# A mixture-of-experts block behind cross-attention: VectorE's order written out, and the last tiles turned on TensorE

### What does this kernel compute?

```python
# x [8,256,256], ctx [8,256,256], masks, W_k, W_o [256,256]; 8 experts, top 2, hidden 512
k = ctx @ W_k.T + b_k
p = softmax(layernorm(x) @ k^T + log(cell_mask) + log(seq_mask))
x = x + (p @ ctx) @ W_o.T + b_o
xf = layernorm(x)                                     # [2048, 256]
xn = layernorm(xf) * ln_scale + ln_bias
probs = softmax(xn @ gate_w.T)
w = the two largest of probs, divided by (their sum + 1e-5)
out = swiglu(xf, sWg, sWu, sWd)                       # shared expert, all rows
for e in range(8):
    out = out + w[:, e] * swiglu(xf, Wg[e], Wu[e], Wd[e])
return x + out                    # swiglu(x, g, u, d) = (silu(x @ g) * (x @ u)) @ d
```

### What was edited?

The first 11 shared tiles now stand before all expert tiles and five behind them (before: 10, two between the first expert tiles, and four). Down products follow four tiles later and stand between gate and up. The norms of the last two attention batches go as one group. VectorE's order in the first seven tiles is written out step by step. For the front shared tiles TensorE adds the residual (a product of x1 with a scaled identity), and ScalarE evicts the sum. The last three tiles' h is transposed by TensorE. The one-hot lanes are two wide operations, and their codes are multiplied into the tile side. The order of the weight chunks and their stage buffers is changed with it. The core of the diff:

```diff
-ATTN_CHUNKS = {2: 0, 4: 1, 6: 2, 7: 3}
+ATTN_CHUNKS = {2: 0, 4: 1, 5: 2, 6: 3}
 POOL_CHUNKS = 4
-SEQ = (0, 1, 2, 3, 4, 6, 7, 5, 9, 10, 8, 12, 13, 15, 16, 11, 18, 19, 21, 22, 14, 24, 25, 17, 20, 23, 26)
-STAGE_OF = [k % 2 for k in range(4)] + [4 + k for k in range(6)] + [0, 1, 2, 3] + [4, 5, 6, 7] + [k % 4 for k in range(9)]
-LATE_WEIGHTS = 18
-ORDER = ([("s", s) for s in range(10)] + [("e", 0), ("s", 10), ("e", 1), ("s", 11)]
-         + [("e", i) for i in range(2, ET)] + [("s", s) for s in range(12, T)])
+SEQ = (0, 1, 2, 3, 4, 6, 7, 9, 10, 12, 13, 15, 16, 5, 18, 19, 8, 21, 22, 11, 24, 25, 14, 17, 20, 23, 26)
+STAGE_OF = ([k % 2 for k in range(4)] + [4 + k for k in range(6)] + [0, 1, 2, 3] + [4, 5, 6] + [k % 4 for k in range(8)]
+            + [0, 1])
+LATE_WEIGHTS = 17
+ORDER = [("s", s) for s in range(11)] + [("e", i) for i in range(ET)] + [("s", s) for s in range(11, T)]
...
-LAG = 3
+LAG = 4
 TWO_OUT = 12
 DOWNS = {n: (n - LAG,) for n in range(LAG, LAST + 1)}
-DOWNS.update({LAST + 1: (LAST - 2, LAST - 1), LAST + 2: (LAST,), LAST + 3: (LAST + 1,), LAST + 4: (LAST + 2,)})
-COMBINED = {LAST + 4: range(0, 4)}
-LAST_COMBINED = 4
+DOWNS.update({LAST + 1: (LAST - 3, LAST - 2), LAST + 2: (LAST - 1, LAST), FT - 2: (LAST + 1,), FT - 1: (LAST + 2, LAST + 3)})
+PE_TURNS = (FT - 3, FT - 2, FT - 1)
+COMBINED = {FT - 2: range(0, 5)}
+LAST_COMBINED = 5
...
+def in_front(n):
+
+    return kind(n) == "s" and n < LAST
...
             def h_out(n):
+                if n in PE_TURNS:
+                    act.wait_ge(th_done, n - FT + 4)
+                    act.wait_ge(d_done, n - 2)
+                    act.activation(h_t[n % 3][:, 0, :, :].rearrange("p j t -> p (j t)"), bank[2 * (n % 3)][:, :], ACT.Copy
+                                   ).then_inc(hhi_ready, 1)
+                    return
...
+            def x1_out(s, n):
+                act.wait_ge(d_done, n + 1)
+                act.activation(x1[:, s, :], down_out(n), ACT.Copy, scale=1.0 / (SH * SW)).then_inc(ys_added, 1)
+
             def results(n):
 
                 for m in DOWNS.get(n, ()):
                     if kind(m) == "e":
                         y_out(expert_of(m))
+                    if in_front(m):
+                        x1_out(ORDER[m][1], m)
 
             def tile(n):
 
                 silu(n)
                 for k in SPLITS.get(n, ())[:1]:
                     split_hi(k)
-                h_out(n)
                 results(n)
+                if n - 1 in PE_TURNS:
+                    h_out(n - 1)
+                if n not in PE_TURNS:
+                    h_out(n)
                 for k in SPLITS.get(n, ())[1:]:
                     split_hi(k)
...
             p_out(B - 1)
-            rough_rstd(B + 2, 0, 2)
+            rough_rstd(B + 2, 0, 4)
             xf_hi(B - 2)
-            rough_rstd(B + 3, 0, 2)
             third_root()
             xf_hi(B - 1)
             act.preload_act_table(ACT.Silu)
             for n in range(FT):
                 tile(n)
-                if n == 6:
+                if n == 8:
                     exponents()
+            h_out(FT - 1)
...
+
...
+            def row_stats(c, a):
+
+                dve.wait_ge(x1_ready, c + 1)
+                alone(dve, dve_passed)
+                for t in range(QT):
+                    i = dve.bn_stats(stats[:, a + t, :], x1[:, c * QT + t, :])
+                return i
+
+            def last_norms():
+
+                n, v, rs = B + 2, ve[:, :], rstd[0][:, :]
+                add_context(B - 2)
+                row_stats(B - 2, 0)
+                xf_lo(B - 3)
+                add_context(B - 1)
+                row_stats(B - 1, QT).then_inc(stats_ready, 1)
+                dve.wait_ge(stats_ready, n)
+                alone(dve, dve_passed)
+                for s in range(2 * QT):
+                    i = dve.bn_aggr(mv[:, s, :], stats[:, s, :])
+                i.then_inc(mv_ready, 1)
+                dve.wait_ge(mv_ready, n)
+                dve.tensor_scalar(v, mv[:, :, 1], LN_EPS, None, ALU.add).then_inc(ve_ready, 1)
+                dve.wait_ge(r0_ready, n)
+                newton(r0[:, :], v, r2[:, :], rs, nt_ready, 3 * (n - 1))
+                dve.tensor_tensor(vr[:, :], mv[:, :, 1], rs, ALU.mult).then_inc(vr_ready, 1)
+                for c in (B - 2, B - 1):
+                    for t in range(QT):
+                        a = (c - B + 2) * QT + t
+                        i = dve.tensor_scalar(rows_of(c)[:, t, :], x1[:, c * QT + t, :], mv[:, a, 0:1], rstd[0][:, a:a + 1],
+                                              ALU.subtract, ALU.mult)
+                    i.then_inc(xf_ready, 1)
+                    if c == B - 2:
+                        dve.wait_ge(vr_ready, B - 1)
+                        dve.tensor_tensor(var3[:, T - 2 * QT:], vr[:, :], rs, ALU.mult).then_inc(var3_ready, 1)
+                        third_norm()
+                xf_lo(B - 2)
+                xf_lo(B - 1)
...
             def h_mul(n):
 
                 dve.wait_ge(u_done, n + 1)
                 dve.wait_ge(act_ready, n + 1)
-                at_least(dve, hlo_ready, n)
+                if n - 1 in PE_TURNS:
+                    dve.wait_ge(th_done, n - FT + 3)
+                else:
+                    at_least(dve, hlo_ready, n)
                 dve.scalar_tensor_tensor(h, bank[2 * (n % 3) + 1][:, :], SH / (SX * SW), g_act[n % 2], ALU.mult, ALU.mult
                                          ).then_inc(h_ready, 1)
 
             def h_low(n):
                 dve.wait_ge(hhi_ready, n + 1)
+                if n in PE_TURNS:
+                    dve.tensor_tensor(h_t[n % 3][:, 1, :, :].rearrange("p j t -> p (j t)"), bank[2 * (n % 3)][:, :],
+                                      h_t[n % 3][:, 0, :, :].rearrange("p j t -> p (j t)"), ALU.subtract).then_inc(hlo_ready, 1)
+                    return
                 dve.wait_ge(h_ready, n + 1)
                 dve.tensor_tensor(h_parts[n % 2][:, I:2 * I], h, h_parts[n % 2][:, 0:I], ALU.subtract).then_inc(hlo_ready, 1)
...
-                dve.tensor_tensor(hot_tile[:, :, :], over_slots(tile_i[:, :], TOP_K * T), over_lanes(pos_hi[:, :], ET),
+                then(dve.tensor_tensor(hot_tile[:, :, :], over_slots(tile_i[:, :], TOP_K * T), over_lanes(pos_hi[:, :], ET),
+                                       ALU.is_equal))
+                dve.tensor_tensor(hot_tile[:, :, :], hot_tile[:, :, :],
+                                  over_lanes(code[:, :, :].rearrange("p k t -> p (k t)"), ET), ALU.mult
+                                  ).then_inc(hot_ready, 1)
+
+            def hot_lanes(k):
+
+                some = slice(k * T, (k + 1) * T)
+                dve.tensor_tensor(hot_lane[:, some, :], over_slots(lane[:, :], T), over_lanes(pos_lo[:, some], P),
                                   ALU.is_equal).then_inc(hot_ready, 1)
-
-            def hot_lanes(some):
-
-                flat_code = code[:, :, :].rearrange("p k t -> p (k t)")
-                for j in some:
-                    i = dve.tensor_scalar(hot_lane[:, j, :], lane[:, :], pos_lo[:, j:j + 1], flat_code[:, j:j + 1],
-                                          ALU.is_equal, ALU.mult)
-                i.then_inc(hot_ready, 1)
...
-            first_parts = {4: logits, 5: choices, 7: positions}
-            parts = {6: places, 7: hot_tiles, FIRST + 1: weights_and_tiles}
-
             def tile(n):
                 h_mul(n)
-                if n in first_parts:
-                    first_parts[n]()
                 for k in SPLITS.get(n, ())[:1]:
                     split_lo(k)
-                h_low(n)
+                if n - 1 in PE_TURNS:
+                    h_low(n - 1)
+                if n not in PE_TURNS:
+                    h_low(n)
                 for m in DOWNS.get(n, ()):
-                    if kind(m) == "s":
+                    if kind(m) == "s" and not in_front(m):
                         y_shared(ORDER[m][1], m)
-                if n in parts:
-                    parts[n]()
-                if n == 7:
-                    for q in range(2):
-                        dve.wait_ge(rows_stored[q], 16 * B // 2)
-                    hot_lanes(range(TOP_K * T))
-                if n == 8:
-                    slots()
+                if n == FIRST + 1:
+                    weights_and_tiles()
                 for k in SPLITS.get(n, ())[1:]:
                     split_lo(k)
                 for t in COMBINED.get(n, ()):
                     add_results(t)
 
-            invert_sums(B - 1, (B - 1) % 2)
-            norms(B + 3, B - 1, None, 0, before_roots=lambda: xf_lo(B - 2), before_xf=third_norm)
-            xf_lo(B - 1)
-            for n in range(FT):
+            last_norms()
+            row_scales()
+            h_mul(0)
+            h_low(0)
+            h_mul(1)
+            logits()
+            h_low(1)
+            first_choice()
+            h_mul(2)
+            second_choice()
+            h_low(2)
+            h_mul(3)
+            places()
+            h_low(3)
```

(135 more changed lines are left out.)

### Where does the old version spend its time?

How to read it: one execution, slowest core, us unless ns; L and a number is a source line. 1 busy time by engine, 2 the same in 40 slices (tenths; PEclk the granted TensorE clock), 3 DMA queues, 4 the chain that set the end, 5 groups by cost and what they waited for, 6 DMA issues and landing times.

```text
span 353.8 us, 5845 instructions
## 1 busy us (share of the span) xinstructions
PE 294.7 (83%) x1757; PEld 189.2 (53%) x1757; DVE 213.6 (60%) x481; ACT 148.5 (42%) x290; POOL 139.8 (40%) x137
## 2 busy tenths in 40 slices
PE   3889689889879809597899999999899999999803
PEld 2668478775345506263456555555466556556501
DVE  2678989997548796398886533324233333333497
ACT  2457175835532702363886434324334343443200
POOL 4689469763000002520244564536345465233000
PEclk9999989998989976899999999999999999999975
DMA  7874369882787311799999879858898897944697
GB/s 230 284 260 136 74 178 262 237 270 67 199 195 112 60 30 41 215 269 191 351 205 314 176 177 162 176 136 159 159 135 203 154 179 179 165 89 107 183 380 253
DMA packets 112812, 65.03 MB, mean 184 GB/s; under 512 B 90688, under 2 KB 104784, under 8 KB 112784
## 3 DMA queue, kind: packets, MB, share of 16 engines
q1 hardware_dynamic: 109040, 54.44, 64.3%
q0 software_dynamic: 3744, 10.23, 11.5%
HBM read 33.57 MB, written 9.45 MB: 122 GB/s over the span
## 4 chain that ended last, share of the span: by engine, by line
PE 50%; DVE 21%; DMA 12%; issue 8%; ACT 5%; SPq 3%; POOL 0%; DVEq 0%; ACTq 0%
PE bank L1143 44%; PE bank L1065 6%; DMA xf<-work 3%; DMA wo<-work 3%; DVE x L1005 2%; DVE hot_lane L963 2%; DMA work<-xrows,g_idx 2%; DVE r L767 2%; DMA x<-in_x_dram 1%; DMA wk<-work 1%; DVE work L693 1%; DMA w_parts<-ybuf 1%; DVE xf L756 1%; DMA work<-work 1%; DVE work L842 1%
## 5 line engine op out<-in xcount | busy, mean ns | idle before, releaser
L1143 PE MATMUL bank<-w_parts,work 128*128 (+1 forms) x468 | 108.8, 383 | 6.1 <-DMA work<-work 4.2
L628 ACT ACTIVATE work<-work 128x512 f16<-128x512 f32 x55 | 34.6, 629 | 106.9 <-DVE work L842 40.7
L1143 PEld LDWEIGHTS bank<-w_parts,work 128*128 128x128 f16 x468 | 46.0, 98 | 55.0 <-issue 4.9
L848 DVE TENSOR_TENSOR work<-work 128x512 f16<-128x512 f32 x55 | 38.0, 690 | 61.9 <-ACT work L628 61.8
L519 POOL DMA_INDIRECT ybuf<-work,s_idx x39 | 40.8, 1046 | 86.8 <-ACT work L635 85.6
L513 POOL DMA_INDIRECT work<-xrows,g_idx x39 | 40.3, 1034 | 73.5 <-DVE s_idx L981 53.4
L1143 PE MATMUL bank<-w_parts,xt 128*128 128x512 f16 x192 | 47.6, 400 | 0.7 <-ACT work L622 0.7
L1143 PE MATMUL bank<-w_parts,wk 128*128 (+1 forms) x228 | 29.7, 283 | 13.4 <-DMA wk<-work 12.4
L842 DVE SCALAR_TENSOR_TENSOR work<-bank,work 128x512 f32<-128x512 f32 x28 | 19.3, 689 | 28.6 <-PE bank L1143 26.5
L1143 PEld LDWEIGHTS bank<-w_parts,wk 128*128 128x128 f16 x228 | 22.6, 101 | 20.8 <-DMA wk<-work 12.8
L1065 PE MATMUL bank<-work 128*128 128x256 f32 x128 | 29.8, 382 | 4.1 <-DVE x L717 1.6
(11 more groups left out here) (158 smaller groups left out, 359.1 us busy)
## 6 DMA issues: line engine op xcount, KB each, us to landing
stage<-in_experts_dram SPq DMA_DIRECT2D x11, 512.0 KB, 5.6
w_parts<-in_experts_dram SPq DMA_DIRECT2D x10, 512.0 KB, 5.2
w_parts<-ybuf SPq DMA_DIRECT2D x8, 512.0 KB, 7.0
hot_lane<-in_experts_dram SPq DMA_DIRECT2D x6, 512.0 KB, 5.3
work<-in_ctx_dk_dram SPq DMA_DIRECT2D x8, 256.0 KB, 3.3
work<-in_cell_mask_dram SPq DMA_DIRECT2D x8, 256.0 KB, 3.6
work<-in_x_dq_dram SPq DMA_DIRECT2D x8, 256.0 KB, 3.9
x<-in_x_dram SPq DMA_DIRECT2D x8, 256.0 KB, 4.6
```

What stands on the lines that cost most here:

```text
L628: act.activation(h_parts[n % 2][:, 0:I], h, ACT.Copy).then_inc(hhi_ready, 1)
L848: dve.tensor_tensor(h_parts[n % 2][:, I:2 * I], h, h_parts[n % 2][:, 0:I], ALU.subtract).then_inc(hlo_ready, 1)
L1143: i = pe.matmul(dst, a, w[:, part, :], start=(j == 0 and m == 0), stop=(j == n - 1 and m == 2))
```

### What were the times without the change?

| | before |
|---|---|
| time, median of 3 | 360.13 us (350.9 to 363.3) |
| time of the profiled execution | 355.53 us |
| its span | 353.8 us |
| granted TensorE clock, mean | 0.946 |
| PE busy | 294.7 us (83%) |
| DVE busy | 213.6 us (60%) |
| ACT busy | 148.5 us (42%) |
| POOL busy | 139.8 us (40%) |
| DMA moved | 65.03 MB, mean 184 GB/s |

### What was expected?

TensorE sets the pace behind attention; before the first expert tile it waits for lanes and gathered rows. -11 - 4 + 4.2 - 3.9 + 2.8 = -12 us of 360 gives 348; predicted 347 us, 338 to 357.

### Did it help?

Run time went up by 5.8%.

| | before | after |
|---|---|---|
| time, median of 4 | 357.62 us (350.9 to 363.3) | 373.14 us (372.74 to 374.85) |
| ratio to before | | 1.058, 95% interval 1.046 to 1.070 |
| span of the profiled execution | 353.8 us | 371.7 us |
| last attention products start | 83.76 | 84.67 |
| logits' first operation starts | 107.19 | 103.74 |

The account below looks back on a forecast made before the run.

Parts of the forecast that it names:

- TensorE has tiles 5 to 10 to run under the routing: Before the first expert tile: a lag of four tiles, and downs between gate and up, leave TensorE work during VectorE's routing steps.
- the 11 us of waits: Before the first expert tile: about 11 of TensorE's 14.3 us of waits (10.1 for lanes, 4.2 for gathered rows) would go.
- 4 us of smaller gaps: Same stretch before the first expert tile: smaller gaps and lowered clock, estimated at some 4 us more to go.
- The start of the logits: VectorE's routing: logits follow tile 1's h step instead of tile 4's, starting near 100 instead of 110.26.
- The first addition, 3.9 us earlier for the tile moved behind: At the end: one shared tile moved behind brings VectorE's additions, which ran from 335.84 on, forward by 3.9 us.
- the way to the other side: Consecutive expert tiles: weight transfers, held back by few stage buffers, starve TensorE 10 us more; about 364 us; slower given 0.11.
- The other half of that rival: Tiles wait for h behind the routing steps; with the weight starvation about 364 us; slower given 0.11.
- Residual products, 4.2 us: On TensorE: 11 residual products of about 0.38 us each add 4.2 us, a little of it falling into gaps.
- The end, +2.8 us: Among the last additions: two h_low, one h_mul and two more additions of a shared result add about 2.8 us.
- The lanes: no gain counted: VectorE's one-hot lanes, 0.22 us each, become two wide operations over as many elements; no gain counted.

### Why was the prediction wrong?

I forecast 347 us, a gain of 12; the kernel took 373.14 us, 1.058 of the time before. **The main cause is that the change put TensorE behind two engines that work in order and were waiting for something else: the front sums (the residual plus the down product of a front shared tile) behind `h_out`, the copy of h's high part, on ScalarE, and the weight loads behind transposes of gathered rows on SyncE.** Moving ScalarE's evictions of these sums ahead of `h_out` alone gave 364.79 us, moving SyncE's loads ahead of the row transposes alone 362.84 us, and both together 357.2 us, 1.002 (0.997 to 1.008) of the kernel before.

- **"TensorE has tiles 5 to 10 to run under the routing": wrong, and with it the 11 us of waits and 4 us of smaller gaps that were to go.** The forecast moved the residual to TensorE and its eviction to ScalarE, and asked only what they cost, not what they wait for. One part came as foreseen: TensorE's wait of 10.1 us for the lanes vanished. But ScalarE reached each eviction only after `h_out`, which waits for VectorE's h, which stands between routing steps; with one bank for the sums, the next down product waited too. That made four gaps of 10.6 us; two more, 2.2 us, stand behind a transpose of h and splits of weights on ScalarE, 12.8 us in all. VectorE had the lanes ready at 129.4 us; TensorE came to them at 136.17, 3 us later than before the change.
- **The start of the logits: misread and mis-sized.** The forecast put the logits, the first routing step, near 100 instead of 110.26; that row is the first step of the choices. The logits began at 107.19 before and at 103.74 after the change, a gain of 3.5 us, not 10, because they wait for the last gate products, whose rows were still being transposed (TensorE waited 2.3 us for them).
- **The first addition, 3.9 us earlier for the tile moved behind, 14.7 us with the 11 and the 4 us and less 4.2 for residual products: it came 13.6 us later**, at 349.44 instead of 335.84. With both moves, counted from the start of the last attention products, it came 4.8 us earlier than before the change (247.27 against 252.08 us).
- **The weights: named as the way to the other side, about 364 us, and given too small a chance.** Expert tiles without shared tiles between them starved TensorE for 9.4 us in three waits; with the old order of tiles, weight chunks and buffers that wait disappeared and the kernel took 365.62 us. What I had not seen is the mechanism. I blamed the few stage buffers; the load was held 4.3 us in SyncE's order, behind a wait for a gather. Issued that much earlier, the same load took the same time (5.16 against 5.22 us) and the gap halved, from 8.46 to 4.01 us. The other half of that rival, tiles that wait for h behind the routing steps, came nearer to what happened in front than the forecast did.
- **The clock after the gaps: not in the sum.** After the gap of 8.5 us the next down product took 2.74 us, against 1.47 with no gap, and the gate and up products behind it 4.38 against 2.75, together 2.9 us more; the granted clock of that stretch was 0.61, against 1.00 between 240 and 280 us (the two levels are 1.2 and 2.4 GHz). The two rows, from the timeline:

```profile
197.59 2.74 PE L1247 MATMUL bank<-w_parts,xf 128*128 128x256 f16 x12 [8.46 <-DVE w_parts L714]
...
200.13 4.38 PE L1247 MATMUL bank<-w_parts,work 128*128 128x512 f16 x12
```

- **Residual products, 4.2 us: near what they cost TensorE, by a wrong reading, and open in what they cost the kernel.** A float32 product stands in the profile as two records, so the 382 ns mean I took is that of half a product. Start to start a product took 0.43 to 0.5 us at the full clock, 4.7 to 5.5 us for eleven. Left out of the kernel with both moves, they were worth 5.3 us by the ratios (1 to 10 by the intervals), but only 1.6 us in the traces at the first addition, where TensorE, without them, waited 4.0 us for gathered rows instead of 0.6. That 4.2 lies between is luck.
- **The end, +2.8 us: the added steps were seen, the sum too small.** From the start of the first addition to the end of the last it took 15.8 us before and 20.07 us after, 4.3 us more. Beside the added steps, the last `h_low` stands among the additions; the last down product then follows TensorE's idle time of 7.0 us and takes 2.75 us, and VectorE waits 1.9 us for it.
- **The lanes: no gain counted, and little was there.** Two operations of 2.28 us and a further 1.46 us for the codes took the place of 7.22 us.

These rows show the clock behind the gap, and how busy TensorE is in one and the same window of the changed kernel and of the one with both moves. Windows of the changed kernel (busy us of PE, PEld, DVE, ACT, POOL, then granted clock, DMA share, GB/s):

```profile
189.00:198.00 9.00, 0.55 (x4) 0.29 (x4) 2.96 (x3) 3.56 (x6) 2.60 (x2) 0.73 1.12 296
198.00:205.00 7.00, 6.69 (x25) 3.21 (x24) 2.06 (x3) 2.50 (x4) 2.36 (x3) 0.61 0.60 129
240.00:280.00 40.00, 37.92 (x232) 22.20 (x231) 13.41 (x20) 12.99 (x29) 18.49 (x19) 1.00 0.81 160
```

and of the kernel with both moves:

```profile
240.00:280.00 40.00, 40.00 (x250) 24.22 (x248) 14.16 (x21) 15.78 (x32) 19.58 (x20) 1.00 0.86 169
```

With both moves the kernel only drew level. A rough account of the missing 12 us, from one profiled execution each: the first addition came 4.8 us earlier instead of 14.7, and 12.3 us of waits are left (6.0 for front sums, 2.1 for a transpose of h ahead of one of them, 4.2 for weights) where the forecast kept 3.3 (14.3 less 11); the end cost 4.3 us instead of 2.8. The waits and the end make 9.0 and 1.5 of the 12 us, but waits that are added up are no experiment. Whether attention ends later too, the runs don't settle.

### What carries over to other kernels?

Before moving an operation to an idle engine, ask what stands ahead of it in that engine's order and what that waits for; an engine's free time is of no use to an operation that stands behind a wait, and with a single buffer the wait passes on to the producer. The same holds for an engine that issues transfers: put loads that need nothing but a free buffer ahead of transfers that wait for data. Where the profile shows an "issue" gap, compare its end with the ends of other engines' instructions: a constant distance (here 0.47 to 0.48 us, six times) gives the releaser away.

### What did the runs show of the hardware?

SyncE's own waits in the changed kernel, between 200 and 330 us (line 352 is the wait for gathered rows):

```profile
SPq L352 <- DMA work<-xrows,g_idx: 47.9, 20, 6.7
```

I had not expected an engine that only issues to be held for 47.9 of 130 us, and every later transfer that it issues with it. The Trainium skill's page "DMA: Bandwidth & Descriptors" (Issuing engines are not separate DMA queues) says that issuing from several engines saves only the sequencer's time to issue, usually small against the transfer. No run here issued the loads from a second engine, so that isn't tested. What the runs add is that an engine's waits for data count too: with the transposes of gathered rows, and so their waits, moved behind the loads on the same engine, the kernel took 10.3 us less.

Three rows of the changed kernel's timeline, at a granted clock of 1.00:

```profile
133.13 0.59 PE L1282 MATMUL bank<-x,ident_y 128*128 128x256 f32 x2
133.57 1.47 PE L1247 MATMUL bank<-w_parts,wo 128*128 128x256 f16 x12
134.88 1.46 PE L1247 MATMUL bank<-w_parts,xt 128*128 128x512 f16 x6
```

A float32 product of 256 columns (two records) held TensorE for 0.44 us, 133.13 to 133.57, a float16 product of the same size for 1.31/12 = 0.109 us, 133.57 to 134.88. The Trainium skill's page "FP8 and Floating Point Precision" (TensorE Precision Notes) counts four passes through the array for true float32; the ratio of 4.0 agrees with it.
